# High and low parts of the feed-forward weights on two engines, another order of attention units and of the end chains

## Chip, cores, metric

One Trainium2 chip; the program runs on its 8 cores, with no communication between them. The metric is device microseconds of the slowest core, the median of the runs. A core has TensorE (matrix products), VectorE, ScalarE, GpSimd and SyncE (here it issues the transfers); the profile calls them PE (and PEld for the weight loads), DVE, ACT, POOL and SP.

## What is computed

One transformer block on x of 2048 tokens by 128 channels:

```python
x = x + layernorm(attention(layernorm(x)))   # 16 heads of 8 channels, rotary positions, causal
x = x + layernorm(ffn(layernorm(x)))

def ffn(x):                                  # D_HID = 512
    h = silu(tlin(x, w1, s1)) * tlin(x, w2, s2)
    h = gelu(tlin(h, h1, s1h))               # 512 x 512
    h = gelu(tlin(h, h2, s2h))               # 512 x 512
    return tlin(h, w3, s3)                   # tlin(x, w, s) = (x @ w.T) * s
```

All inputs are float32, and the products need more than one pass of a reduced type. So a matrix is split into a high part (the value rounded to the reduced type fp32r) and a low part (what is left), and three of the four products are added up (`PAIRS`, L47). The change touches where these parts of the feed-forward weights are made.

## The kernel before

**Work of a core.** Core c has the 256 tokens c, c + 8, ... as queries, in two row blocks j = 0 and j = 1 of 128. Keys and values of all tokens are made on every core (up to about 36 us). The heads stand in four groups g of four. A unit u is a pair (g, j), and `ORDER` (L59) lists the eight units. Because of the causal mask a unit of j = 0 is short (4 slots of 2 key tiles, 6 row maxima) and one of j = 1 long (8 slots, 14 row maxima).

**A unit's steps.** TensorE makes scores for the row maxima (L608, with a mask product L587 on the diagonal) in a ring of three PSUM banks, and VectorE reduces each bank (L1151). When all maxima of a unit are there, VectorE joins them (L1155), TensorE spreads them ("neg", L613) and VectorE writes them into the queries (L1162). Then each slot of the unit runs: score products (L657) in one of two pairs of banks, the exponential on ScalarE (`exponents`, L885), on the diagonal a cut by GpSimd (`cut`, L998), and the products with the values (`weighted`, L681). The unit's output is copied out (`o_copy`, L881), transposed on TensorE (L618) and divided by its row sums on VectorE ("norm", L1170 and L1172).

**End chain of a row block j.** After its four norms: transposition ("aturn", L622) and bias on VectorE (L1177), the output projection ("proj", L627, with the bias product L639), moments on VectorE (`norm_stats`, L1104), the inverse root on GpSimd (`y_root`, L1010), "ln1" (L1124 and L1127, and the moments of the sum), a root, "ln2" (L1138 for the feed-forward's input; L1141 makes `x1`, which only the last addition reads), "turn" (L630) and its high and low parts (L1188, L1190). The feed-forward starts when both row blocks are there: L757 (w1 and w2), L765 (h1, h2), L792 (w3), and a last layer norm.

**Parts of the weights.** w1 with w2, h1 and h2 are ten tiles of 128 x 512. `half` (L973) runs on GpSimd: an even n makes a high part (L995, a multiplication by 1 into fp32r), an odd one the low part (L991). They lie in memory of the first stage, so the first one of each matrix waits until that stage has read it.

**The order.** Each engine runs a fixed list. `schedule()` (L111) makes the four lists when the program is built: it keeps an estimated time of each engine (`t`), collects what TensorE could do next (`found`: a turn, a row maximum, a slot's scores, a slot's product with the values), and takes the one with the least `urgency` (L211), which is its possible start and a penalty from the weights `W` (L108). `later` holds steps of VectorE that wait for a root, `held` keeps turns back in one stretch, and where TensorE would be idle it puts in spare products on zeros (L582), which feed nothing. `fill` (L131) puts halves into GpSimd's list where they end in time; before, it is called ahead of each cut and ahead of a root. As the engines then run their lists in order and wait by semaphores, the times of the schedule decide only the order.

SyncE issues the transfers from one list, which the change doesn't touch: w1 and w2, h1 between copies of the keys, w3, then h2.

Of the kernel before, what the change touches and what calls it, by code (L numbers as in the profile page):

```python
# [58 lines left out]
ORDER = [(0, 0), (1, 0), (0, 1), (1, 1), (2, 1), (3, 1), (2, 0), (3, 0)]  # L59
# [48 lines left out]
W = (0.44, 0, 1.347, 9.872, 0.088, 1.757, 6.326, 0, 3, 0.309, 0.111)  # L108


def schedule():  # L111
# [5 lines left out]
    halves_from = 5.0  # L117
# [13 lines left out]
    def fill(until):  # L131
        nonlocal halves
        cost = 1.49 if halves % 2 == 0 else 1.28
        while halves < HALVES and max(t["pool"], halves_from) + cost <= until:
            t["pool"] = max(t["pool"], halves_from) + cost
            pool.append(("half", halves))
            halves += 1
            cost = 1.49 if halves % 2 == 0 else 1.28
        if halves == HALVES and ("w3", 0) not in pool and t["pool"] + 1.26 <= until:
            t["pool"] += 1.26  # L140
            pool.append(("w3", 0))
# [19 lines left out]

    while mx_at < len(FIRST):
# [10 lines left out]
    while pv < len(SLOTS) or turns or later:  # L173
# [6 lines left out]
        held = ("proj", 0) in dve and ("ln1", 0) not in dve  # L180
        if turns and not held:
            found.append((max(turns[0][0], free[ring % MRING]), "turn"))
# [28 lines left out]
        def urgency(f):  # L211
# [3 lines left out]
            waits = {"turn": W[0], "max": W[1] if t["dve"] < start + W[2] else W[3],  # L215
# [47 lines left out]
        elif kind == "st":  # L263
# [7 lines left out]
            act.append(("exp", st))  # L271
            if st in CUT_INDEX:
                fill(t["act"] + 0.3)
# [26 lines left out]
RING_TILES = _at  # L300
LN_COUNT = {e: n + 1 for n, e in enumerate(e for e in DVE_ORDER if e[0] in ("proj", "ln1"))}
# [3 lines left out]
def block_kernel(nc, x_in, own_in, pack_in, wo_in, cos_in, sin_in, maskb_in, bo_in, s3_in,  # L305
# [5 lines left out]
    with ctx:  # L311
# [78 lines left out]


# [405 lines left out]
        def _(act):  # L797
# [98 lines left out]

            for kind, n in ACT_ORDER:
                if kind == "exp":
                    exponents(n)
                else:  # L900
# [26 lines left out]
        def _(pool):  # L927
# [45 lines left out]
            def half(n):  # L973

                k, second = divmod(n, 2)
                parts, whole_w, loaded, at = ((w12_parts, w12, w12_loaded, 0) if n < W12_HALVES else
                                              (h1_parts, h1, h1_loaded, W12_HALVES) if n < W12_HALVES + H1_HALVES
                                              else (h2_parts, h2, h2_loaded, W12_HALVES + H1_HALVES))
                k -= at // 2
                if n == 0:  # L980
                    pool.wait_ge(xt_turned, NCH)
                if n == W12_HALVES:
                    pool.wait_ge(v_proj, NCH)
                    pool.wait_ge(q_proj, OWN)
# [357 lines left out]
```

## Time and profile before

| | |
|---|---|
| median of 3 runs | 130.15 us (130.12 to 130.16) |
| the profiled execution | 129.84 us |
| its span on the slowest core (core 5) | 128.1 us (cores 126.5 to 128.1) |
| granted TensorE clock, mean by core | 0.993 to 1.000 |
| PE / PEld busy | 120.0 / 84.8 us |
| DVE busy | 89.8 us |
| ACT busy | 68.1 us |
| POOL busy | 64.2 us |

The time is that of the whole execution; the span runs from the first to the last instruction on one core. Matrix products are pipelined and their ends are modelled, so a busy PE is not one at its peak. The stages: keys, queries and values to about 36 us, attention to about 98, end chains to about 107, feed-forward to the end. In the rows below, the chain of waits gives start, duration, engine, tile and line; the timeline gives start, duration, engine, line, operation, written and read tiles with their shapes, and in brackets the idle time before it and what ended it.

### The profile page before, as it was taken

How to read it: one execution, taken by the hardware profiler on the slowest of the kernel's cores; microseconds unless marked ns; L12 is line 12 of the kernel's file. 1: busy time of each engine (PE TensorE's matmuls, PEld its weight loads, DVE VectorE, ACT ScalarE, POOL GpSimd, SP SyncE). 2: the span in 40 equal slices, each digit the busy share in tenths (PEclk: the TensorE clock that was granted, in tenths of full speed). 3: DMA queues.
4: the chain of work that ended last, by engine and by line, in shares of the span. 5: the costliest groups of instructions: out<-in, count | busy, mean ns of one | idle time of the engine just before them, and what ended most of it. 6: DMA issues, size and time to landing. Idle time of an engine off the chain costs nothing.

```text
span 128.1 us, 3665 instructions; the slowest of 8 cores (126.5 to 128.1 us)
## 1 busy us (share of the span) xinstructions
PE 120.0 (94%) x1416; PEld 84.8 (66%) x1416; DVE 89.8 (70%) x225; ACT 68.1 (53%) x122; POOL 64.2 (50%) x116
## 2 busy tenths in 40 slices
PE   5999987999899999999999999999999998999970
PEld 2444476367666855577777767887776545999960
DVE  0364699689889999989988989897424575813142
ACT  1444176963873610695685486687776100849130
POOL 8567615503318699985974986913443150000011
PEclk9999999999999999999999999999999999999998
DMA  2899996354447888432220000000000000000001
GB/s 72 149 260 162 259 220 204 58 77 104 124 131 123 159 174 143 113 121 91 87 82 0 5 0 5 0 8 0 5 0 5 0 0 5 0 0 0 0 5 41
DMA packets 5490, 9.59 MB, mean 75 GB/s; under 512 B 865, under 2 KB 2402, under 8 KB 5282
## 3 DMA queue, kind: packets, MB, share of 16 engines
q1 hardware_dynamic: 5474, 9.36, 31.6%
q8 instruction: 12, 0.20, 0.6%
q14 instruction: 4, 0.03, 0.1%
HBM read 6.86 MB, written 0.13 MB: 55 GB/s over the span
## 4 chain that ended last, share of the span: by engine, by line
PE 70%; DMA 7%; DVE 7%; ACT 5%; issue 4%; SPq 2%; POOLq 1%; POOL 0%; DVEq 0%; ACTq 0%
PE PS L681 14%; PE PS L608 12%; PE PS L657 9%; PE PS L765 9%; DMA X<-in_x 7%; PE PS L582 7%; ACT PR L892 5%; PE PS L587 4%; PE PS L534 3%; PE PS L757 3%; PE PS L613 2%; PE PS L575 2%; DVE K L1094 1%; DVE K L1085 1%; DVE K L1102 1%
## 5 line engine op out<-in xcount | busy, mean ns | idle before, releaser
L1151 DVE TENSOR_REDUCE mpart<-PS 128x1 f32<-128x512 f32 x80 | 50.1, 684 | 3.4 <-PE PS L608 3.0
L892 ACT ACTIVATE PR<-PS 128x1024 f32<-128x1024 f32 (+3 forms) x48 | 36.5, 812 | 19.3 <-PE PS L657 19.2
L608 PE MATMUL PS<-KP,QB 64*128 64x512 f32 x80 | 32.3, 523 | 0.1
L1004 POOL TENSOR_SCALAR_AFFINE_SELECT PR<-PR 128x64 f32<-128x64 f32 x64 | 14.6, 258 | 19.0 <-ACT PR L892 19.0
L657 PE MATMUL PS<-QB,KP 64*128 64x256 f32 (+3 forms) x192 | 22.1, 281 | 0.6 <-ACT PR L892 0.2
L582 PE MATMUL PS<-warm 128*128 128x512 bf16 x76 | 20.3, 402 | 1.4 <-POOL warm L928 1.4
L657 PEld LDWEIGHTS PS<-QB,KP 64*128 64x128 f32 x192 | 18.7, 185 | 4.1 <-ACT PR L892 2.8
L681 PE MATMUL PS<-PR,values 128*32 128x128 f32 (+7 forms) x768 | 21.3, 246 | 0.0
L681 PEld LDWEIGHTS PS<-PR,values 128*32 128x32 f32 x768 | 15.9, 109 | 5.1 <-issue 3.2
L1010 POOL TENSOR_TENSOR rstd<-var,nhalf 128x1 f32<-128x1 f32 x6 | 3.5, 587 | 24.6 <-DVE var L1110 24.6
L608 PEld LDWEIGHTS PS<-KP,QB 64*128 64x128 f32 x80 | 12.4, 189 | 4.6 <-issue 1.6
L582 PEld LDWEIGHTS PS<-warm 128*128 128x128 bf16 x76 | 7.6, 103 | 9.9 <-issue 2.7
L995 POOL TENSOR_SCALAR h_high<-h 128x512 fp32r<-128x512 f32 x8 | 11.9, 1493 | 0.0
L943 POOL TENSOR_TENSOR Klow<-K,Khigh 128x512 fp32r<-128x512 f32 x4 | 5.1, 1271 | 11.9 <-ACT Khigh L815 11.9
L991 POOL TENSOR_TENSOR h_low<-h,h_high 128x512 fp32r<-128x512 f32 x8 | 10.2, 1281 | 0.6
L587 PE MATMUL PS<-maskb 64*128 64x512 bf16 x32 | 10.4, 386 | 0.1
L1034 DVE BATCH_NORM_STATS2 stats<-X 128x6 f32<-128x128 f32 x16 | 3.5, 278 | 6.7 <-DMA X<-in_x 6.7
L534 PE MATMUL PS<-XT,pack 128*128 128x512 f32 x16 | 7.8, 611 | 0.1
L827 ACT ACTIVATE XN<-X,nmr,rstd 128x128 f32<-128x128 f32 x12 | 5.1, 484 | 4.6 <-DVE nmr L1048 4.6
L906 ACT ACTIVATE silu<-PS,pack 128x256 f32<-128x256 f32 x4 | 1.9, 475 | 9.2 <-PE PS L757 9.2
L948 POOL MEMSET KP<- 128x2048 f32 x3 | 5.4, 1803 | 1.4 <-DVE XN L1051 1.4
L938 POOL TENSOR_TENSOR rstd<-var,nhalf 128x4 f32<-128x4 f32 x4 | 4.0, 1012 | 3.1 <-DVE var L1041 2.9
(119 smaller groups left out, 175.2 us busy)
## 6 DMA issues: line engine op xcount, KB each, us to landing
h<-in_h SPq DMA_DIRECT2D x8, 256.0 KB, 2.7
X<-in_x SPq DMA_DIRECT2D x4, 256.0 KB, 8.1
cos<-in_cos SPq DMA_DIRECT2D x4, 256.0 KB, 8.9
sin<-in_sin SPq DMA_DIRECT2D x4, 256.0 KB, 8.1
KP<-Khigh SPq DMA_DIRECT2D x8, 128.0 KB, 3.8
w<-in_w SPq DMA_DIRECT2D x1, 512.0 KB, 7.4
KP<-Khigh SPq DMA_DIRECT2D x8, 64.0 KB, 2.3
KP<-Klow SPq DMA_DIRECT2D x4, 128.0 KB, 4.2
```

Of the source, the lines that this page charges most:

```text
L534: last = nc.tensor.matmul(PS[:, bank_of(k) + a, :], const("wk")[:, a * C:(a + 1) * C], XT[:, cols_of(k)], start=True, stop=True)
L582: nc.tensor.matmul(PS[:, bank, :], warm[:, 0:P], warm[:, :], start=True, stop=True)
L587: nc.tensor.matmul(ring_tile(n), maskb[rows, 0:P], maskb[rows, P:], start=True, stop=False)
L608: last = nc.tensor.matmul(tile, queries, KP[rows, g, c * CH:(c + 1) * CH], start=(c < t), stop=True)
L657: last = nc.tensor.matmul(PS[:, SBANK + PAIRS_G * (s % SRING) + p, at:at + blocks * PAIR_COLS], KP[rows, g, kt * P:(kt + 1) * P], QB[rows, ...
L681: last = nc.tensor.matmul(PS[SLOT * h:SLOT * (h + 1), OB, q0:P], values[:, first:first + SLOT], weights, start=(kt == 0), stop=(kt == HBLO ...
L765: return nc.tensor.matmul(PS[:, bank + m, 0:ROWS], weights[w][:, k, m * P:(m + 1) * P], inputs[x][:, k, :], start=(k == 0 and n == 0), sto ...
L892: nc.scalar.activation(PR[:, s % PRING, :, :, :].rearrange("p m (k b) c -> p (m k) (b c)", k=KPS)[:, :, 0:width], PS[:, bank:bank + PAIRS_ ...
L991: nc.gpsimd.tensor_tensor(parts[1][:, k, :], whole_w[:, k, :], parts[0][:, k, :], ALU.subtract).then_inc(w_split, 1)
L995: nc.gpsimd.tensor_scalar(parts[0][:, k, :], whole_w[:, k, :], 1.0, None, ALU.mult).then_inc(w_high, 1)
L1004: nc.gpsimd.affine_select(out=edge, in_=edge, pattern=[[0, PAIRS_G], [0, PAIR], [CORES, STEP]], base=CORES - 1, channel_multiplier=-1, com ...
L1151: nc.vector.tensor_reduce(dst, tile, AX.X, ALU.max).then_inc(ring_used, 1)
```

## The change

- ScalarE makes the ten high parts (`high_part`, a copy into fp32r), each placed behind an exponential by `fill`, at most one in a call; `fill` is now called after every exponential. `second_from` keeps the parts of h2 from starting before 32 us of the schedule's time, which counts from unit 0's neg. GpSimd keeps the ten low parts, each waiting for its high part.
- `ORDER`: the units of j = 1 now stand second to fifth, and three short units stand last.
- Turns are sorted by a `level`, which has its own penalty, and `held` now keeps turns back from proj 0 to ln2 0 (before: to ln1 0). `W` has new values.
- `x1` of row block 0 is made after the list of VectorE (`shifted(0)`), and the wait between the two instructions of a norm counts norms in their order.

```diff
-ORDER = [(0, 0), (1, 0), (0, 1), (1, 1), (2, 1), (3, 1), (2, 0), (3, 0)]
+ORDER = [(0, 0), (0, 1), (1, 1), (2, 1), (3, 1), (1, 0), (2, 0), (3, 0)]
...
-W = (0.44, 0, 1.347, 9.872, 0.088, 1.757, 6.326, 0, 3, 0.309, 0.111)
+W = (0.266, 0, 4.517, 10.751, 0.094, 1.525, 8.466, 0, 4, 0.187, 0.106, 0.221)
...
-    halves_from = 5.0
+    halves_from, second_from = 5.0, 32.0
+    high_end = 0.0
...
     def fill(until):
-        nonlocal halves
-        cost = 1.49 if halves % 2 == 0 else 1.28
-        while halves < HALVES and max(t["pool"], halves_from) + cost <= until:
-            t["pool"] = max(t["pool"], halves_from) + cost
-            pool.append(("half", halves))
+
+        nonlocal halves, high_end
+        highs = 1
+        while halves < HALVES:
+            if halves % 2 == 0:
+                start = max(t["act"], halves_from if halves < W12_HALVES + H1_HALVES else second_from)
+                if not highs or start > t["act"] + 0.01:
+                    break
+                highs = 0
+                t["act"] = start + 0.65
+                high_end = t["act"] + hop
+                act.append(("high", halves // 2))
+            else:
+                start = max(t["pool"], high_end)
+                if start + 1.28 > until and (start > until or halves < HALVES - 1):
+                    break
+                t["pool"] = start + 1.28
+                pool.append(("half", halves))
             halves += 1
-            cost = 1.49 if halves % 2 == 0 else 1.28
...
+    def level(e):
+        if e[0] == "norm":
+            last = any(f[1] == ("norm", norm_before(0)) for f in turns)
+            return 1 if ORDER[e[1]][1] == 1 else 0 if last else 2
+        return 0 if e[1] == 0 or e[0] == "turn" else 1
...
-        held = ("proj", 0) in dve and ("ln1", 0) not in dve
+        held = ("proj", 0) in dve and ("ln2", 0) not in dve
         if turns and not held:
+            turns.sort(key=lambda f: (level(f[1]), f[0]))
             found.append((max(turns[0][0], free[ring % MRING]), "turn"))
...
-            waits = {"turn": W[0], "max": W[1] if t["dve"] < start + W[2] else W[3],
+            waits = {"turn": (0.0, W[11], W[0])[level(turns[0][1])] if turns else 0.0, "max": W[1] if t["dve"] < start + W[2] else W[3],
                      "st": W[4] if t["act"] < start + W[5] else W[6], "pv": W[7] if st - pv >= W[8] else W[9]}
...
             act.append(("exp", st))
+            fill(t["act"] + 0.3)
             if st in CUT_INDEX:
-                fill(t["act"] + 0.3)
...
+NORM_COUNT = {e[1]: n + 1 for n, e in enumerate(e for e in DVE_ORDER if e[0] == "norm")}
...
+        def weight_rows(n):
+
+            if n < W12_HALVES // 2:
+                return w12_parts, w12, n
+            n -= W12_HALVES // 2
+            return (h1_parts, h1, n) if n < H1_HALVES // 2 else (h2_parts, h2, n - H1_HALVES // 2)
...
+            def high_part(n):
+
+                parts, whole_w, k = weight_rows(n)
+                if n == 0:
+                    act.wait_ge(xt_turned, NCH)
...
+                if whole_w is w12:
+                    act.wait_ge(w12_loaded, 16)
+                else:
+                    act.wait_ge(h1_loaded if whole_w is h1 else h2_loaded, 16 * (k + 1))
+                nc.scalar.activation(parts[0][:, k, :], whole_w[:, k, :], ACT.Copy).then_inc(w_high, 1)
...
             def half(n):
...
+                parts, whole_w, k = weight_rows(n // 2)
...
-                if second:
-                    pool.wait_ge(w_high, n // 2 + 1)
-                    nc.gpsimd.tensor_tensor(parts[1][:, k, :], whole_w[:, k, :], parts[0][:, k, :],
-                                            ALU.subtract).then_inc(w_split, 1)
-                else:
-                    pool.wait_ge(loaded, 16 * (k + 1) if n >= W12_HALVES else 16)
-                    nc.gpsimd.tensor_scalar(parts[0][:, k, :], whole_w[:, k, :], 1.0, None,
-                                            ALU.mult).then_inc(w_high, 1)
+                pool.wait_ge(w_high, n // 2 + 1)
+                nc.gpsimd.tensor_tensor(parts[1][:, k, :], whole_w[:, k, :], parts[0][:, k, :],
+                                        ALU.subtract).then_inc(w_split, 1)
...
+            def shifted(j):
+                dve.wait_ge(shift_ready, OWN - j)
+                nc.vector.tensor_scalar(x1[:, j, :], Xown[:, j, :], shift[:, j:j + 1], None,
+                                        ALU.subtract).then_inc(x1_ready, 1)
...
-                        dve.wait_ge(shift_ready, OWN - j)
-                        nc.vector.tensor_scalar(x1[:, j, :], Xown[:, j, :], shift[:, j:j + 1], None,
-                                                ALU.subtract).then_inc(x1_ready, 1)
+                        if j:
+                            shifted(j)
...
-                    dve.wait_ge(rec_ready, u + 1)
+                    dve.wait_ge(rec_ready, NORM_COUNT[u])
...
             for e in DVE_ORDER[len(FIRST):]:
                 entry(e)
+
+            shifted(0)
```

## Rows read from the trace of the kernel before

**Rows 1.** Busy time of each engine by stretch (number of instructions), clock, transfers.
```profile
52.41:90.51 38.10, 37.74 (x689) 28.96 (x685) 33.69 (x60) 26.32 (x35) 26.89 (x47) 1.00 0.12 39
90.51:97.96 7.45, 7.16 (x196) 5.45 (x194) 2.44 (x15) 5.35 (x10) 3.64 (x16) 1.00 0.02 4
97.96:107.47 9.51, 9.11 (x45) 4.35 (x44) 6.31 (x29) 1.56 (x2) 2.34 (x4) 1.00 0.00 0
```

**Rows 2.** Chain of waits in order of time, from unit 1's neg on.
```profile
40.65 0.37 PE PS L613 x2
...
49.77 0.24 PE PS L613 x2
...
79.70 0.37 PE PS L613 x2
...
85.21 0.37 PE PS L613 x2
...
89.68 0.37 PE PS L613 x2
...
90.59 1.03 ACT PR L892
...
93.63 0.45 PE PS L657 x4
94.16 1.03 ACT PR L892
...
97.46 0.50 PE PS L681 x29
...
98.22 0.22 PE PS L582
...
107.47 3.22 PE PS L757 x24
```

**Rows 3.** Groups by form: number, busy us, mean ns of one, idle before.
```profile
L995 POOL TENSOR_SCALAR h_high<-h 128x512 fp32r<-128x512 f32 x8 | 11.9, 1493 | 0.0
...
L815 ACT ACTIVATE Khigh<-K 128x512 fp32r<-128x512 f32 x4 | 2.5, 627 | 1.3 <-DVE K L1102 1.2
```

**Rows 4.** Issues of h1 and h2: ns least, median, most; first and last start.
```profile
L492 SPq DMA_DIRECT2D h<-in_h x8: 328/328/566, 27.5 to 63.7; - x8
```

**Rows 5.** VectorE's reductions of score banks (L1151) in one stretch: busy us, number.
```profile
36.18:90.51 54.33, 46.39 (x74) 1.00 0.31 73
```

**Rows 6.** Timeline: unit 7's neg, the end chains, and a root at the end.
```profile
90.09 0.42 DVE L1162 SCALAR_TENSOR_TENSOR QB<-PS,QB 128x256 fp32r<-128x256 f32 x1 [0.70 <-PE PS L613]
...
97.72 0.19 DVE L1172 TENSOR_TENSOR AT<-PS,rec 128x32 f32<-128x32 f32 x1
...
98.26 0.35 DVE L1177 TENSOR_SCALAR aT<-PS,pack 128x128 f32<-128x128 f32 x1 [0.35 <-PE PS L622]
...
99.01 0.19 DVE L1172 TENSOR_TENSOR AT<-PS,rec 128x32 f32<-128x32 f32 x1
...
100.78 0.34 DVE L1177 TENSOR_SCALAR aT<-PS,pack 128x128 f32<-128x128 f32 x1
...
101.35 0.38 PE L627 MATMUL PS<-wo,aT 128*128 128x128 f32 x2
...
102.55 0.63 POOL L1010 TENSOR_TENSOR rstd<-var,nhalf 128x1 f32<-128x1 f32 x1 [1.02 <-DVE var L1110]
...
103.57 0.35 DVE L1124 SCALAR_TENSOR_TENSOR Xown<-PS,rstd,Xown 128x128 f32<-128x128 f32 x1
...
104.87 0.58 POOL L1010 TENSOR_TENSOR rstd<-var,nhalf 128x1 f32<-128x1 f32 x1 [0.60 <-DVE var L1110]
...
106.30 0.34 DVE L1138 TENSOR_SCALAR yn<-Xown,mv,rstd 128x128 f32<-128x128 f32 x1
...
124.99 0.63 POOL L1010 TENSOR_TENSOR rstd<-var,nhalf 128x1 f32<-128x1 f32 x1 [0.34 <-DVE var L1110]
...
125.76 0.35 DVE L1259 SCALAR_TENSOR_TENSOR yn<-yn,rstd,x 128x128 f32<-128x128 f32 x1 [0.28 <-POOL rstd L1010]
```

## Prediction before the run

> **What bounds the kernel now.** I read the stages first [rows 1]. In the long attention stretch, 52.41 to 90.51, TensorE is busy for 37.74 of 38.10 us, VectorE for 33.69, ScalarE for 26.32 and GpSimd for 26.89: the two engines between which the change moves work are the two with room. After the last row maximum the picture turns over: from 97.96, where the last product with the values ends, to 107.47, where the feed-forward starts, ScalarE and GpSimd are nearly idle, and TensorE's 9.11 us are mostly the spare products that `schedule()` puts into gaps.
>
> Then the chain of waits in order of time [rows 2]. Its "neg" products (L613) mark the units: neg 1 at 40.65, neg 2 at 49.77, neg 5 at 79.70, neg 6 at 85.21, neg 7 at 89.68. So three intervals, in which one long unit's maxima run beside another long unit's slots, take 79.70 - 49.77 = 29.93 us; two short units' maxima take 5.51 and 4.47. Once the maxima are over, a short unit's slots take 94.16 - 90.59 = 3.57, each time with TensorE waiting 1.03 for the first exponential. No GpSimd work stands on this chain: its high and low parts are not what the attention waits for. The stretch from 97.96 to 107.47 is one dependent chain for each of the two row blocks (j = 1 and j = 0), and both are in it together.
>
> **High parts to ScalarE.** Ten instructions of 1.49 us leave GpSimd, 14.9 us; its ten low parts stay; ScalarE takes ten copies of the shape of its Khigh copies, 0.63 each, 6.3 us [rows 3]. What GpSimd gains buys nothing by itself. ScalarE has the time: 11.8 us idle between 52.41 and 90.51 [rows 1]. But each copy stands in order between two exponentials, and the score products two slots on wait for the exponential behind it (two banks): that is what queues behind it, on ScalarE and then on TensorE. Bounds: nothing, if all ten fall where ScalarE waits for scores anyway, to 6.3 us, if all are on the path. A gain is excluded, as no cut is on the chain. In the rows ScalarE stands on the path only where the chain waits for an exponential, mostly the first of a unit, and has 30% idle time to catch up, so I stay near the lower end: **+0.25**, not half of one copy.
>
> The new wait for loads on ScalarE costs nothing: the last of h1 and h2 is issued at 63.7 [rows 4] and SyncE's queue is not touched. `second_from` is 32 us from the schedule's zero, which lies at unit 0's neg, near 36.2 (where the maxima of unit 1 start), so h2's first high part comes near 68. If a load were late, every exponential behind it would stand. The low part's wait for its high part now points to ScalarE. Behind it on GpSimd stand cuts, and behind those the products with the values; the schedule counts with the copy's end, and GpSimd has 14.9 us less to do, so I cost it at nothing, at most at a copy's 0.63 each time it is late.
>
> **The order of the units.** Before, unit 1 is short; after, units 1 to 4 are long and 5 to 7 short. Neg 1 now follows 16 maxima instead of 8 (both counts hold the two maxima of the next unit that go first). 74 maxima took 46.39 us [rows 5], 0.627 each, so neg 1 comes 8 x 0.627 = 5.0 later, near 45.7. The same three long intervals put neg 4 near 45.7 + 29.93 = 75.6, where before neg 5 stood at 79.70. From there both orders have one long unit's slots and two short units to go; before that took 97.96 - 79.70 = 18.26. After, one short unit more is left. It costs between 3.57 (slots alone) and 5.51 (beside the first short unit's maxima); I take 4.47, a short unit's maxima beside another unit's slots, which is its usual company. The attention ends at 75.6 + 18.26 + 4.47 = 98.3, **+0.37** against 97.96, between -0.5 and +1.4. The new `W` and levels change which of several possible steps comes first; no row prices that, and I leave it to the same bounds: a step put too early costs at most the 1.03 of one such wait, one put better gains one of the two seen.
>
> **The end chains.** The last long unit, (3, 1), is now fourth from the end, so j = 1's chain (four normalisations, turn, projection, two layer norms, turn) can run beside three short units. It fits: TensorE has two waits of 1.03 there [rows 2], and from 90.51 on VectorE is busy for 2.44 of 7.45 us [rows 1]. `held` in turn keeps a turn of the other block out from proj 0 to ln2 0. What is left at the end is j = 0's chain alone. Step by step, each taken where nothing else was in between [rows 2, 6]:
> - copy of the last output, transposition and normalisation: 97.96 to 99.20, 1.24;
> - turn and bias: from 97.91 to 98.61 (taken on j = 1), 0.70;
> - projection: 101.12 to 101.73, 0.61;
> - moments and root: 101.73 to 103.18, 1.45;
> - root to VectorE: 125.62 to 125.76, 0.14;
> - sum, moments, root: 103.57 to 105.45, 1.88; root to VectorE again 0.14;
> - ln2, transposition, high part, first product: 106.30 to 107.47, 1.17.
>
> Together 7.33 against 9.51, -2.18. The difference is what j = 0 waited for on VectorE and TensorE while j = 1's instructions went first. Spare products still fill the gaps, and one that overshoots holds the chain for about 0.2 [rows 2]; I allow two, +0.4: **-1.78**. Bounds: -2.18 to 0 (j = 1's chain not done in time, it meets j = 0's as before). `shifted(0)` moves behind the chain at no cost: VectorE waits there for the silu anyway, and only the last instructions read its result. If that cover were gone it would cost its one instruction. The rec_ready count follows the new order and adds no wait.
>
> **Sum.** +0.25 + 0.37 - 1.78 = -1.16 on the profiled execution's 129.84 (its span is 128.1), that is 128.7. That execution lies 0.31 under the median of the runs shown, 130.15; carried over: 130.15 - 1.16 = **129.0**.
>
> **Rivals.**
> *A, the copies bite (slower).* The schedule sets a copy behind an exponential without asking whether the next one is urgent. Every copy on the path costs 0.63. For: TensorE is busy for 99% of the long stretch [rows 1], so a stall there is not made up. Against: 11.8 us of idle ScalarE. It decides from the second copy or third on ((1.16 + 0.25) / 0.63 = 2.2). With half of the ten on the path: 5 x 0.63 - 0.25 = +2.9, 131.9.
> *B, VectorE is the bound (no change).* If j = 1's instructions come ahead of the last maxima, neg 7 slips by them: about half of the 6.31 us that VectorE works in the end chains [rows 1], 3.2, and four normalisations of two short instructions, the product among them 0.19 [rows 6], near 0.37 each and 1.5 together. Neg 7's update on VectorE, which ends at 90.09 + 0.42 = 90.51, would end at 95.2. From the scores of unit 7 to the end of the attention it is 97.96 - 93.63 = 4.33 [rows 2]: 99.5. With the end chain of 7.33 + 0.4 that makes 107.2 against 107.47, and with the copies 130.1. For: VectorE has 88% in the long stretch, and its maxima come at an even pace. Against: `urgency` gives a maximum no penalty and j = 1's steps 0.221, so they go mostly where no maximum is ready. By the Trainium skill ("Perfetto Trace Analysis", Identifying the Most-Contended Engine) TensorE is not judged by its matmul time but by its weight loads, and the engine with the highest occupancy is the one to relieve; weight loads fill 28.96 of 38.10 us here, so by that rule it is VectorE, and a change that takes nothing from it gives what B gives. The trace so far leans the other way, as the chain runs through TensorE.
> *C, the end is not shortened (slower).* Unit 4's last slots come so late that j = 1's chain ends with j = 0's: the end stays at 9.51 and the other terms remain, +0.62, 130.8. For: the slots run one to two units behind the maxima. Against: the three short units' 3 x 3.57 = 10.7 us are longer than the whole end chain was.
> *D, all goes well.* The additional short unit at its lower price (-0.90), copies free (-0.25), no spare product in the way (-0.4): 127.4.
>
> **How the numbers follow.** Forecast 0.46, within 0.8 of 129.0; A 0.15, B 0.12, C 0.10, D 0.17. Two in ten may lie outside: below 127.0 little of D, above 131.4 most of A. B's and C's times are inside; the forecast's own range is 128.2 to 129.8. A difference of 0.2% (0.26 us) is about what a measurement can tell from none. Faster: the forecast 0.45, D 0.17, and small parts of B (0.05), C and A (0.02 each): 0.71. Same: 0.08, most of it B. Slower: A 0.12, C 0.07, B 0.02: 0.21.
>
> **What would show it.** Right: GpSimd without the 1.49 us group and ten copies of 0.63 on ScalarE; neg 1 near 45.7 and neg 4 near 75.6; the last L681 product ending near 98.5; 7.3 to 7.8 us from there to the first L757 product, with no j = 1 instruction on VectorE in between. Wrong: a chain that goes through the copies or through waits of L657 for exponentials inside the long units (A), neg 7 later than 92 with VectorE without gaps (B), j = 1's moments after the last L681 product (C). A later end of the attention by more than 2 us would make the prediction wrong whatever the end chain does.

## The result, and the profile after

The changed kernel took 131.44 us (median), the one before 130.16 on the same chip: 1.0102 times as long, 95% interval 1.0083 to 1.0122. It is slower by 1.3 us, where the forecast was 1.2 faster. The profiled execution took 131.98, with a span of 130.1. Medians are over all executions, ratios and intervals over those outside a slower state that some executions fall into, of the kernel before as well.

What follows compares stretches on the cores' own timelines, between starts of TensorE's products: the first of neg 0 and the last of neg 7, that and the last product with the values (0.2 ahead of its end), that and the first of the feed-forward. They agree to 0.1 us on most cores, while the start of neg 0 itself moves between 33.6 and 36.1 from core to core. Where cores differ, the table gives the range.

| kernel | to neg 7 | to the last product with values | to the feed-forward | sum |
|---|---|---|---|---|
| before | 54.5 | 8.0 | 9.7 | 72.2 |
| after | 53.3 | 11.5 to 12.0, mostly 11.75 | 8.75 | 73.5 to 74.0, mostly 73.8 |

Line numbers of after: L642 neg, L686 scores, L710 products with the values, L651 turn of the outputs, L668 and L656 bias and projection, L786 the feed-forward's first products, L942 the new copies, L1033 the low parts, L1060 the scaling of w3, L1167 the first layer norm's sum, L1214 the normalisation, L1230 and L1232 the last turn's two parts. First the groups of ScalarE and GpSimd (busy us, mean ns, idle before), which answer to [rows 3]:

```profile
L942 ACT ACTIVATE h_high<-h 128x512 fp32r<-128x512 f32 x8 | 5.1, 635 | 0.0
...
L1033 POOL TENSOR_TENSOR h_low<-h,h_high 128x512 fp32r<-128x512 f32 x8 | 10.2, 1280 | 6.4 <-ACT h_high L942 6.4
```

The 1.49 us group is gone from GpSimd and the copies take 0.635 each, as costed. Now the stages, which answer to [rows 1] (the columns are those of that view):

```profile
55.61:89.73 34.12, 34.08 (x636) 26.48 (x636) 30.71 (x56) 25.00 (x38) 17.30 (x39) 1.00 0.11 34
89.73:100.96 11.23, 10.53 (x247) 7.94 (x246) 3.79 (x21) 7.46 (x13) 6.22 (x24) 1.00 0.01 3
100.96:109.54 8.58, 7.50 (x36) 3.48 (x36) 5.45 (x23) 1.56 (x2) 2.33 (x4) 1.00 0.00 0
```

From the last maximum to the last product with the values it is 11.23 where it was 7.45; the end chain is 8.58 where it was 9.51. The chain of waits, to set beside [rows 2], says what stands there:

```profile
45.68 0.27 PE PS L642 x2
...
75.04 0.37 PE PS L642 x2
...
88.90 0.41 PE PS L642 x2
...
91.85 0.99 ACT PR L921
92.89 0.82 ACT PR L921
...
94.16 0.26 PE PS L651
...
94.85 1.14 PE PS L710 x57
95.99 0.61 issue
96.60 0.25 PE PS L710 x6
96.85 0.59 PE PS L686 x8
97.45 0.41 PE PS L668 x2
97.86 0.42 PE PS L656 x2
...
99.38 0.64 PE PS L710 x32
...
100.64 1.15 DVE Xown L1167
...
102.79 0.20 DVE AT L1214
...
108.67 0.30 DVE XT_high L1230
108.99 0.29 DVE XT_low L1232
109.28 0.21 DVE XT_high L1230
109.54 3.23 PE PS L786 x24
```

Four things are to be seen. Neg 1 at 45.68 and neg 4 at 75.04 are near the forecast 45.7 and 75.6; as neg 0 starts 0.5 later on this core (35.8) than on the one of the rows before (35.3), they came 0.5 and 1.1 earlier against it. Behind neg 7 (earlier than before) two waits for ScalarE remain, but the turn and projection of j = 1 (94.16, 97.45, 97.86) do not lie in them: they are links of the chain. Inside the products of slot 43 TensorE stands for 0.61 and the profile names nothing that it waits for. And in the end a j = 1 instruction, the sum of the first layer norm, takes 1.15 us ahead of j = 0's last normalisation, and j = 1's last turn (108.67, 108.99) goes ahead of j = 0's.

### The profile page after: what moved, and what is told of

Read it like the earlier page. It is cut to its first block, busy times and chain, and to the rows that moved or that the text cites. A ratio compares the mean times of both kernels' runs of the same rounds, so it can differ in the third digit from the quotient of the medians.

```text
span 130.1 us, 3666 instructions; the slowest of 8 cores (128.7 to 130.1 us)
## 1 busy us (share of the span) xinstructions
PE 121.7 (93%) x1415; PEld 84.7 (65%) x1415; DVE 90.4 (69%) x225; ACT 73.6 (57%) x132; POOL 49.8 (38%) x106
## 4 chain that ended last, share of the span: by engine, by line
PE 84%; DVE 7%; issue 4%; ACT 2%; POOL 1%; POOLq 1%; DVEq 0%; ACTq 0%
PE PS L710 14%; PE PS L637 14%; PE PS L611 13%; PE PS L686 10%; PE PS L794 9%; PE PS L563 6%; PE PS L616 4%; PE PS L786 2%; ACT PR L921 2%; PE PS L642 2%; PE PS L604 2%; PE PS L592 2%; PE PS L554 1%; DVE K L1140 1%; PE PS L573 1%
## 5 line engine op out<-in xcount | busy, mean ns | idle before, releaser
L921 ACT ACTIVATE PR<-PS 128x1024 f32<-128x1024 f32 (+3 forms) x48 | 37.2, 813 | 16.3 <-PE PS L686 16.1
L686 PE MATMUL PS<-QB,KP 64*128 64x256 f32 (+3 forms) x192 | 23.1, 286 | 0.2
L710 PE MATMUL PS<-PR,values 128*32 128x128 f32 (+7 forms) x768 | 22.0, 246 | 0.6 <-issue 0.6
L611 PE MATMUL PS<-warm 128*128 128x512 bf16 x75 | 21.1, 422 | 1.4 <-POOL warm L977 1.4
L686 PEld LDWEIGHTS PS<-QB,KP 64*128 64x128 f32 x192 | 18.3, 185 | 3.4 <-ACT PR L921 2.0
L710 PEld LDWEIGHTS PS<-PR,values 128*32 128x32 f32 x768 | 15.7, 109 | 6.6 <-issue 4.9
L637 PEld LDWEIGHTS PS<-KP,QB 64*128 64x128 f32 x80 | 12.8, 189 | 4.8 <-DVE mpart L1193 2.4
L1033 POOL TENSOR_TENSOR h_low<-h,h_high 128x512 fp32r<-128x512 f32 x8 | 10.2, 1280 | 6.4 <-ACT h_high L942 6.4
L616 PE MATMUL PS<-maskb 64*128 64x512 bf16 x32 | 9.9, 386 | 0.1
L992 POOL TENSOR_TENSOR Klow<-K,Khigh 128x512 fp32r<-128x512 f32 x4 | 5.1, 1276 | 11.8 <-ACT Khigh L844 11.8
L1033 POOL TENSOR_TENSOR w_low<-w,w_high 128x512 fp32r<-128x512 f32 x2 | 2.6, 1281 | 10.4 <-ACT w_high L942 10.4
```

The costliest lines, as they stand in the source:

```text
L611: nc.tensor.matmul(PS[:, bank, :], warm[:, 0:P], warm[:, :], start=True, stop=True)
L616: nc.tensor.matmul(ring_tile(n), maskb[rows, 0:P], maskb[rows, P:], start=True, stop=False)
L637: last = nc.tensor.matmul(tile, queries, KP[rows, g, c * CH:(c + 1) * CH], start=(c < t), stop=True)
L686: last = nc.tensor.matmul(PS[:, SBANK + PAIRS_G * (s % SRING) + p, at:at + blocks * PAIR_COLS], KP[rows, g, kt * P:(kt + 1) * P], QB[rows, ...
L710: last = nc.tensor.matmul(PS[SLOT * h:SLOT * (h + 1), OB, q0:P], values[:, first:first + SLOT], weights, start=(kt == 0), stop=(kt == HBLO ...
L921: nc.scalar.activation(PR[:, s % PRING, :, :, :].rearrange("p m (k b) c -> p (m k) (b c)", k=KPS)[:, :, 0:width], PS[:, bank:bank + PAIRS_ ...
```

## The experiments

All times below are medians, ratios against the kernel before on the same chip. The edits are cut to the lines that matter, and `...` marks a cut. The stretches of all runs, in the order of the table above (what each run changes stands below):

| run | to neg 7 | to last values | to feed-forward | sum | us | ratio, interval |
|---|---|---|---|---|---|---|
| e1 | 52.8 | 10.9 to 12.8 | mostly 8.8 | 72.5 to 74.0 | 130.86 | 1.0057, 1.0033 to 1.0081 |
| e7 | 52.8 | 10.9 to 11.8 | 8.8 | 72.5 to 73.3 | 131.24 | 1.0067, 1.0038 to 1.0097 |
| e5 | 56.1 | 8.0 | 9.7 | 73.8 | 131.63 | 1.0111, 1.0084 to 1.0138 |
| e3 | 52.4 | mostly 11.3 | mostly 9.5 | 73.2 to 74.3 | 131.39 | 1.0100, 1.0040 to 1.0160 |
| e4 | 56.5 | 8.0 | 11.3 | 75.9 | 133.52 | 1.0243, 1.0201 to 1.0285 |
| e8 | 53.3 | 10.2 to 11.0 | 9.7 | 73.2 to 74.1 | 131.31 | 1.0104, 1.0072 to 1.0136 |
| e2 | 53.3 | 11.5 to 11.8 | 8.05 | 72.8 to 73.1 | 131.11 | 1.0071, 1.0037 to 1.0104 |
| e6 | 54.5 | 9.8 to 10.2 | 8.8 to 11.6 | 73.1 to 76.3 | 133.57 | 1.0288, 1.0257 to 1.0319 |
| e11 | 54.5 | 9.8 to 10.5 | 8.8 to 9.3 | 73.1 to 74.1 | 131.45 | 1.0096, 1.0072 to 1.0120 |
| e9 | 54.5 | 8.9 | 9.1 to 10.8 | 72.5 to 74.2 | 131.82 | 1.0133, 1.0112 to 1.0154 |
| e12 | 54.5 | 8.9 | 7.6 | 71.0 | 129.17 | 0.9923, 0.9899 to 0.9946 |
| e10 | 53.3 | 10.9 to 11.8 | 7.65 | 71.9 to 72.8 | 130.19 | 1.0015, 0.9996 to 1.0035 |
| e15 | 53.3 | 11.2 to 11.6 | 7.65 | 72.2 to 72.6 | 130.38 | 1.0012, 0.9990 to 1.0033 |
| e14 | 53.3 | 11.2 to 11.6 | 8.75 | 73.3 to 73.6 | 131.40 | 1.0086, 1.0057 to 1.0114 |
| e13, e16, e17 | 53.3 | 10.9 to 11.1 | 8.75 | 72.9 to 73.1 | 131.33, 130.90, 131.39; one run each | |
| e18 | 53.3 | 11.4 to 11.9 | 8.75 | 73.4 to 74.0 | 131.61; one run | |

**The copies.** e1 shrinks each copy to one column; it leaves the high parts out, and TensorE reads the low parts in their place. e7 gives the high parts back to GpSimd inside after's lists. e5 puts the copies into the kernel before, and places GpSimd's low parts and the scaling of w3 anew between its cuts.

```
e1:  -nc.scalar.activation(parts[0][:, k, :], whole_w[:, k, :], ACT.Copy)
     +nc.scalar.activation(thin[:, n:n + 1], whole_w[:, k, 0:1], ACT.Copy)
...
e7:  +ACT_ORDER = [e for e in ACT_ORDER if e[0] != "high"]
     +nc.gpsimd.tensor_scalar(parts[0][:, k, :], whole_w[:, k, :], 1.0, None, ALU.mult)   # in half(), ahead of the low part
...
e5:  +_lows = {7: [1, 3, 5], 15: [7, 9, 11], 23: [13, 15], 28: [17], 29: [19], 31: ["w3"]}   # behind which cut
...
     +for _n, _s in {0: 4, 1: 8, 2: 10, 3: 12, 4: 16, 5: 18, 6: 20, 7: 25, 8: 27, 9: 29}.items():
     +    ACT_ORDER.insert(ACT_ORDER.index(("exp", _s)) + 1, ("high", _n))
...
```

> The changed kernel with its four lists as they are, but ScalarE copies one column of each weight tile instead of 512, into a tile of its own; GpSimd's low parts keep their size and subtract the tile from itself, and TensorE reads them in place of the high parts: so the high parts are left out. If the copies between the exponentials delay the attention (rival A), ten times some 0.45 us leave ScalarE: the attention ends 1.5 to 3 us earlier and the kernel takes 128.5 to 130. If the order in which slots and maxima stand is what counts, ScalarE only waits longer: within 0.5 us of the changed kernel's 131.4, and the interval from unit 7's neg to the last product with the values stays near 12 us.

> The changed kernel with its lists, but the high parts made by GpSimd right in front of each low part, as before the change. If the copies on ScalarE cost 1.2 us and GpSimd has the room (38% busy in the changed kernel), the stretch from unit 0's neg to the feed-forward falls from 73.8 to 72.5 to 73: 130.0 to 130.7. If GpSimd's longer pairs (2.8 us instead of 1.3) then hold cuts up, the gain is lost in late cuts: 131 to 132.

> The kernel before with its own lists for TensorE and VectorE and its own unit order; only the ten high parts go to ScalarE, each behind an exponential, and GpSimd keeps the low parts. In the changed kernel, leaving the copies out took 1.2 us from the stretch from unit 0's neg to the feed-forward (73.8 to 72.6 on most cores). If a copy in front of an exponential costs by itself, this kernel is slower than before by 0.6 to 1.5 us: 130.7 to 131.6, stretch 72.8 to 73.7 against 72.2. If the copies cost only in the changed list, where slots come late, it stays within 0.3 us of 130.1.

e1 and e7 agree: without copies neg 7 comes 0.5 earlier and the best cores stand at 72.6, against 73.8. About 0.8 of that difference is TensorE's unexplained wait, which after has on all eight cores, e7 on four and e1 on three; it gets its own runs below. In e5 neg 7 comes 1.5 later. Its chain on the slowest core:

```profile
44.45 0.62 ACT w_high L925
45.08 0.71 ACT PR L904
...
64.62 0.62 ACT h_high L925
65.24 0.92 ACT PR L904
...
76.28 0.63 ACT h_high L925
...
80.88 1.25 POOL h_low L1016
82.12 0.42 POOL PR L1025 x2
82.54 0.36 POOL h_low L1016
```

Three copies are links, each ahead of an exponential (L904) that TensorE waits for. Neg 4, at 72.43, is already 1.4 late against neg 0, and up to there no GpSimd work of the list is a link; the two low parts ahead of cuts (L1025) come later and with the third copy add about 0.1 (on cores 0 and 3, just as late, the first two copies alone are links, and no low part). So copies do have a price of their own in the list of before, as the first of the two theories had it, and the sum of 73.8 is at its upper end. In after's list, where no copy is a link, they cost a third of that.

**Order and weights.**

```
e3:  ORDER as before, the rest as after
...
e4:  +W = (0.44, 0, 1.347, 9.872, 0.088, 1.757, 6.326, 0, 3, 0.309, 0.111, 0.44)
```

> The changed kernel with the unit order of before; the schedule is run again with the new weights and levels, the copies stay on ScalarE. If three short units last is what costs, the interval from unit 7's neg to the last product falls from 12.1 to 8 to 9 us, and the kernel takes 128.5 to 129.5. If the new weights cost (they place row maxima ahead of slots), the list still leaves eleven slots' scores behind unit 7's neg and the interval stays at 11 to 12.5: 130.5 to 131.5, less 0.8 for the scaling of w3, which comes earlier in this list.

> The changed kernel with the schedule's weights of before (0.44 for the new twelfth one), new unit order, copies on ScalarE. Its list leaves eight slots behind unit 7's neg, as before the change, and eleven in the changed kernel. If the weights cost, the interval from that neg to the last product is 8.5 to 9.5 us, and the kernel takes 129 to 130. If the unit order costs whatever the weights, the neg itself comes later by what the interval gains, and the kernel stays at 130.6 to 131.5 (0.8 of the fall would be the scaling of w3, which comes earlier here).

The two halves don't separate. The lists that `schedule()` writes leave the scores of 8 slots behind neg 7 in the kernel before and in e4, and of 11 in after and in e3: it is the weights that do this, in either order. With the old weights in the new order the maxima come 3.3 us later and the end grows to 11.3. The order of the units alone can't be priced by them.

**j = 1's steps.** e8 has after's order and weights, high parts on GpSimd, w3 early, but j = 1's turn and projection and the whole end as before.

```
+PE_ORDER[PE_ORDER.index(("pv", 46)):] = [("pv", 46), ("norm", 6), ("pv", 47), ("aturn", 1), ("fill", 1, 48), ("norm", 7),
+    ("fill", 1, 48), ("proj", 1), ("fill", 1, 48), ("aturn", 0), ("bias", 0), ...
...
```

> The lists of the changed kernel with the high parts back on GpSimd, w3 scaled right behind the last low part, and j = 1's turn and projection moved behind the last products with the values, where the kernel before had them, with its spare products and its order of VectorE's end. So it has the new order of the units and weights, and neither copies on ScalarE nor reordered end chains. Without copies the stretch from neg 7 to the last product with the values took 11.0 us, in the kernel before 8.0. Theory 'j = 1's steps stand on TensorE's path': they take 0.26 + 0.83, so it falls to about 9.9. Rival 'the list itself leaves three slots more behind neg 7, and the steps fit into waits': it stays at 10.8 to 11. Either way the end chain is that of before, 9.7, so from neg 0 to the feed-forward's first product 72.4 (52.8 + 9.9 + 9.7) or 73.5, against 72.2 before: 130.3 or 131.5 us.

On the four cores without the unexplained wait it is 10.2, where e7's have 10.9 to 11.0, and those of e10, where w3 stands as here, 10.9: the steps cost 0.7 to 0.8 of their 1.1 on TensorE, between what the two theories expected (9.9, and 10.8 to 11). For the most part they do not fit into waits. Neg 7 came at 53.3 and not 52.8, as in e10: with the high parts on GpSimd, w3 ahead of the last cuts costs 0.5 there.

**The end chains.** e2 moves the scaling of w3 in after; e6 gives the kernel before a reordered end; e11, e9 and e12 mend it step by step.

```
e2:  +POOL_ORDER.insert(POOL_ORDER.index(("half", HALVES - 1)) + 1, ("w3", 0))
e6:  DVE: norm 2 to 5, aturn 1, proj 1, norm 0, norm 1, ln1 1, norm 6, ln2 1, norm 7, aturn 0, turn 1, proj 0, ...
e11: -("norm", 6), ("fill", 1, 48), ("norm", 7), ("fill", 1, 48), ("aturn", 0)
     +("norm", 6), ("fill", 2, 48), ("norm", 7), ("fill", 7, 48), ("aturn", 0)
e9:  DVE: ..., proj 1, norm 6, ln1 1, norm 7, aturn 0, ln2 1, proj 0, ln1 0, turn 1, ln2 0, turn 0; spare products in each gap
e12: DVE: ..., proj 1, norm 6, norm 7, sum 1, aturn 0, ln1 1, proj 0, ln2 1, ln1 0, turn 1, ln2 0, turn 0
```

> The changed kernel with one move on GpSimd: the scaling of w3 stands right behind the last low part instead of between the first two roots of the end. If the 1.15 us of the first ln1 sum (0.35 before) is the two-input instruction of VectorE waiting while GpSimd's scaling runs, that sum takes 0.35 again, unit 7's norm is no longer late, and the end chain from the last product with the values shrinks from 8.6 to 7.8: 130.6 to 130.8. If the sum is long for another reason, or the chain waits elsewhere, no change: 131.4.

The end fell by 0.7. In after GpSimd scales w3 while VectorE adds j = 1's projection to its input, in e2 it doesn't (GpSimd and VectorE of after, then VectorE of e2):

```profile
100.38 1.27 POOL L1060 TENSOR_TENSOR w<-w,s 128x512 f32<-128x512 f32 x1
100.64 1.15 DVE L1167 SCALAR_TENSOR_TENSOR Xown<-yb,rstd,Xown 128x128 f32<-128x128 f32 x1
...
105.81 0.35 DVE L1167 SCALAR_TENSOR_TENSOR Xown<-PS,rstd,Xown 128x128 f32<-128x128 f32 x1 [0.65 <-POOL rstd L1048]
```
```profile
100.17 0.34 DVE L1169 SCALAR_TENSOR_TENSOR Xown<-yb,rstd,Xown 128x128 f32<-128x128 f32 x1
```

The 1.15 ends 0.14 after the scaling; alone it is 0.34, and the same sum for j = 0, whose input lies in PSUM, takes 0.35. By the Trainium skill ("SBUF — State Buffer", Who interferes with whom) a VectorE instruction with two SBUF inputs contends with a GpSimd instruction that reads SBUF; yb and Xown are two such inputs, and the trace agrees, at 0.8 us.

> The kernel before with only the end lists rewritten by hand: the norms, turn, projection, first layer norm and turn of row block 1 run beside the slots of the last two short units, the copy of unit 5's output stands one exponential earlier on ScalarE, one root stands between two cuts, and both x1 come behind the chain; unit order, weights, maxima and high parts are those of before. If the step of the prediction on the end chains holds (7.3 to 7.8 us left when row block 0 is alone), the last product with the values ends 0 to 0.5 us later and the chain behind it falls from 9.5 to about 8: 128.5 to 129.2, ratio 0.988 to 0.993. If the added steps of TensorE push the last slots by as much as they save at the end, as the changed kernel suggests, it stays at 129.9 to 130.5.

> The run with the ends alone, with 7 spare products more: one more between the last product with the values and norm 7 and six more behind norm 7, where TensorE stood idle for 1.57 us. Theory 'the idle TensorE let its granted clock fall to 0.50 from about 99 to 109': all cores stay at 1.00 and the end takes 8.7 on each of them, as on the two cores that had kept it; 73.0 from neg 0 to the feed-forward, about 130.9 us. Rival 'the fall has another cause': cores at 0.50 with ends of 10.2 to 11.6 again, 133.5.

e6 was the worst of the end's versions, in large part by TensorE's clock: its two cores that kept the clock stand at 73.1, the others at 74.6 to 76.3. Its core 0 (stages of 2 us; the third number from the end is the granted clock):

```profile
98.00:100.00 2.00, 1.21 (x33) 0.84 (x33) 0.38 (x3) 0.48 (x2) 1.82 (x7) 0.93 0.03 8
100.00:102.00 2.00, 1.78 (x36) 1.21 (x36) 1.46 (x9) 0.93 (x2) 0.11 (x2) 0.50 0.00 0
...
108.00:110.00 2.00, 2.00 (x6) 0.76 (x5) 0.68 (x3) 0.00 (x0) 0.55 (x1) 0.51 0.00 0
110.00:112.00 2.00, 1.89 (x10) 0.73 (x7) 0.07 (x1) 0.00 (x0) 0.00 (x0) 1.00 0.04 8
```

Just ahead of the fall TensorE had waited 0.79 at the start of slot 45's products, for a cut that stood on GpSimd behind j = 1's root (the root waited 0.96 for VectorE). Cores 0 and 5 fell to 0.50, that is 1.2 GHz, right behind this wait, and stayed there for about 10 us. Cores 2, 3, 4 and 6 fell later, for 3 to 4 us, behind a second wait of 1.57 that stands behind norm 7; cores 1 and 7, with both waits, stayed at 1.00. The added spare products of e11 were expected to keep all cores at 1.00, and did not: the first wait lies ahead of them, and behind it seven of eight cores fell. But they filled the second wait, no core fell there, and all were back by 102: the end is 8.8 to 9.3, against 10.2 to 11.6 on e6's cores that fell.

> The kernel before with the end chains alone reordered, as in the run with the ends alone, but with spare products in every gap of the end, the first root behind the last cut, norm 7 not behind the second layer norm of j = 1, and j = 1's last turn in the gap before j = 0's ln2. Theory 'the end chains are a gain of their own, and the copies and the order of the units lose it': neg 0 to neg 7 stays 54.5, neg 7 to the last product with the values 8.9 to 9.1 (8.0 and j = 1's 1.1), the end 7.3 to 7.6; 70.8 to 71.2 against 72.2, so 128.8 to 129.2 us, at a granted clock of 1.00 in the end. Rival 'the steps only move from the end into the attention': 72.0 to 72.4, within 0.2 us of before.

With the root behind the last cut the middle stretch is 8.9, as expected, but the end 9.1, and 10.8 on two cores. TensorE and VectorE of core 1:

```profile
98.43 0.81 PE L601 MATMUL PS<-warm 128*128 128x512 bf16 x3
100.65 0.30 PE L641 MATMUL PS<-pack,AT 128*128 128x128 f32 x1 [1.41 <-DVE AT L1193]
```
```profile
98.96 0.35 DVE L1148 SCALAR_TENSOR_TENSOR Xown<-yb,rstd,Xown 128x128 f32<-128x128 f32 x1 [0.38 <-POOL rstd L1029]
...
100.10 0.17 DVE L1191 RECIPROCAL rec<-PS 128x4 f32<-128x4 f32 x1
```

Norm 7's transposition ended at 98.59; its reciprocal ran at 100.10, behind j = 1's sum and moments: 1.5 us. On cores 0 and 7 the clock then fell as well: it was 0.50 to 0.68 in stages of 2 us between 102 and 106.

> The old order with the new end, with j = 1's first layer norm taken apart: its sum behind norm 7, its moments behind the copy of j = 0's turn, its second layer norm in the wait for j = 0's root. In the run before it, norm 7 stood on VectorE from 98.57 to 100.10 behind j = 1's sum and moments while TensorE was idle for 1.41 us. Theory 'the end chains are a gain, and what ate it was norm 7 behind j = 1's layer norm': neg 0 to neg 7 54.5, neg 7 to the last product with the values 8.9, the end 7.6 to 7.8 at a granted clock of 1.00 on all cores; 71.1 against 72.2, so about 128.9 us. Rival 'the end has a floor near 9, whatever goes first': 72.2 to 72.5, no gain.

e12 came out as expected, to 0.1 us in each stretch, on all eight cores. TensorE goes on without a gap, and norm 7 is first on VectorE:

```profile
99.69 0.81 PE L601 MATMUL PS<-warm 128*128 128x512 bf16 x3
100.44 0.30 PE L641 MATMUL PS<-pack,AT 128*128 128x128 f32 x1
```
```profile
99.89 0.18 DVE L1192 RECIPROCAL rec<-PS 128x4 f32<-128x4 f32 x1
...
100.22 0.35 DVE L1148 SCALAR_TENSOR_TENSOR Xown<-yb,rstd,Xown 128x128 f32<-128x128 f32 x1
```

This version, the kernel before with neither copies nor a new order of the units, beats both kernels: 129.17 against 130.09.

**TensorE's wait inside slot 43.** e14 moves slot 45's scores between the products of slots 41 and 42; e13, e16, e17 and e18 change one call of spare products near the start, from 3 to 11, 5, 8 and 1. The run of 64 products holds all of slots 40 to 43, 16 each; the expectation of e13 says slots 42 and 43.

```
e14: +PE_ORDER.remove(("st", 45)); PE_ORDER.insert(PE_ORDER.index(("pv", 42)), ("st", 45))
e13: -warm_up(3)
     +warm_up(11)
```

> The changed kernel with eight spare products more near its start, far ahead of unit 0's neg; nothing else. Theory 'TensorE runs out of instructions at a fixed place of its stream, while it takes the 64 short products of slots 42 and 43 faster than new ones come': the wait inside slot 43's products moves with the count, from 6 products left to 14 left. Rival 'it waits for data (a cut, an exponential, a bank)': it stays at 6 left.

> The changed kernel with the scores of slot 45 moved from behind the products of slot 43 to between those of slots 41 and 42. Theory 'instructions run out in the long run of short products': with scores in between, which take longer for each instruction, the wait of 0.34 to 0.89 us shrinks or goes; neg 7 to the last product with the values falls from 11.5 to 12.1 to about 11.2 on all cores, 130.8 us. Rival 'a wait for data': the wait stays where it was, or shows at the moved scores as a wait for an exponential, and the stretch does not fall.

> The changed kernel with two spare products more near its start. Theory 'the wait sits at a fixed count of TensorE's instructions': it is seen with 8 products of slot 43 left, on most cores, 0.34 to 0.89 us. Rival 'any change of the start shifts the timing and it goes, or it stays at 6 left': no wait, or 6 left.

> The changed kernel with five spare products more near its start. Fixed count: 11 products of slot 43 left, perhaps shorter or on fewer cores than with two, since eight made it go. Rival: no wait, or 6 left.

> The changed kernel with two spare products fewer near its start. Fixed count: 4 products of slot 43 left, on all cores as in the changed kernel. Rival: no wait, or 6 left.

TensorE's products of slots 40 to 43 on core 0, of after, of e8 (j = 1's turn, one product, moved from ahead of them to behind), of e18 and of e13:

```profile
93.82 1.21 PE L710 MATMUL PS<-PR,values 128*32 128x128 f32 x58
95.64 0.25 PE L710 MATMUL PS<-PR,values 128*32 128x16 f32 x6 [0.61 <-issue]
```
```profile
93.38 1.21 PE L725 MATMUL PS<-PR,values 128*32 128x128 f32 x59
94.95 0.25 PE L725 MATMUL PS<-PR,values 128*32 128x16 f32 x5 [0.36 <-issue]
```
```profile
93.97 1.22 PE L710 MATMUL PS<-PR,values 128*32 128x128 f32 x60
95.71 0.24 PE L710 MATMUL PS<-PR,values 128*32 128x16 f32 x4 [0.53 <-issue]
```
```profile
95.08 1.23 PE L710 MATMUL PS<-PR,values 128*32 128x128 f32 x64
```

One product fewer ahead of it, and 5 are left instead of 6; two fewer, and 4 are left, on all eight cores. So the wait sits at a fixed place of TensorE's instruction stream, behind its first 1153 products, and not at a datum. With 2 products more, a step of 0.09 is all that is left of it, on seven cores and at the place expected, 8 left; with 5 or 8 more nothing shows at 11 or 14 left. It needs, then, both the place and the time at which TensorE gets there: some 58 short products in 1.2 us ahead of it. Without it the changed kernel stands at 72.9 to 73.1 instead of 73.8.

e14, which breaks up the run, has the wait on three cores still, at the same count: the four products of slot 45's scores now stand ahead, and 10 are left instead of 6. There the 32 products of slots 42 and 43 take longer (core 1, then core 0, which has no wait):

```profile
95.69 0.88 PE L712 MATMUL PS<-PR,values 128*32 128x64 f32 x32
```
```profile
95.21 0.60 PE L712 MATMUL PS<-PR,values 128*32 128x64 f32 x32
```

On the other five the wait is gone, but half of the gain is lost again (11.2 to 11.3 instead of 10.9).

That TensorE is short of instructions there fits all of this, and the trace's transfers bear it out. In the span of a run lie 12 of the kind "instruction" with 16,384 bytes each, one for every 250 or so of TensorE's 3038 recorded instructions in after; no other engine has that many. After's core 0 has one, 1.28 us long, that starts at 92.95 (the view runs from 92.9 to 95.7):

```profile
q8 instruction: 1, 0.02, 2.9%
```

In the twelve versions that hold this place (after, e1, e2, e7, e8, e10, e13 to e18; 96 cores) 42 cores wait. On each of these TensorE came to the place (the start of the product ahead of it) 0.4 to 1.25 us after that transfer's end, and went on 1.2 to 1.6 us after it; on each of the other 54 it came 1.3 us or more after it. The trace does not name the engine that a transfer is for, and no run moved a transfer alone. The Trainium skill ("Runtime: NRT & Kernel Launch", Instruction fetch mechanics) has instructions arrive in blocks of 256, each fetched while the one before is worked off, with the cost of a crossing mostly hidden. The trace agrees with the size of the blocks; here the crossing showed, with 0.26 to 0.89 us.

**The change mended.** e10: e7 with w3 early and j = 1's last turn in the gap ahead of j = 0's second layer norm; e15: with e14's move too.

```
+DVE_ORDER.remove(("turn", 1))
+DVE_ORDER.insert(DVE_ORDER.index(("ln2", 0)), ("turn", 1))
```

> The changed kernel with three things put right: the high parts back on GpSimd, w3 scaled right behind the last low part, and j = 1's last turn moved to the gap before j = 0's second layer norm. Theory 'three separate costs, which add up': 1.2 for the copies, 0.75 for w3, 0.65 for the turn, so from neg 0 to the feed-forward 73.8 - 2.6 = 71.2, the end 7.3 to 7.5, and 128.9 to 129.2 us. Rival 'the new order of the units keeps what it costs, the end chain has its own floor': not below 72.2, no gain on the kernel before.

> The mended version of the changed kernel (high parts on GpSimd, w3 early, j = 1's turn in the gap before the second layer norm) with the same move of slot 45's scores. There three of eight cores had the wait, at 72.5 to 72.7 from neg 0 to the feed-forward, the others 71.9, the kernel before 72.2. Theory 'the wait is all that the mended version lacks': 71.9 on all cores, about 129.7 us. Rival 'breaking the run costs the next exponential more than the wait did': 72.5 or more.

The end came to 7.65, 0.4 less than in e2, by the turn's new place. Both versions are level with the kernel before (1.0015 and 1.0012, the intervals hold 1). On its five cores without the wait e10's sum is 71.9, 0.7 more than the theory's: 0.5 by w3's new place on GpSimd, and 0.2 as the turn gave 0.4 instead of 0.65. e15 has the wait on one core instead of three, and pays 0.3 for the broken run on all. By the time, the rival was right: in this list the new order and j = 1's steps take back what the end gives.

## Why the prediction was wrong

*Copies, +0.25.* About right: 72.9 to 73.1 (e13, e16, e17) against 72.6 for e7's cores without the wait, +0.4. Rival A's mechanism did not decide: no copy is a link of after's chain. It is real all the same: in e5, in the list of before, three copies are links and cost most of 1.5.

*Order of the units, +0.37.* Right as far as it can be told, together with the new weights, which no run separates from it. e8 without the wait stands at 53.3 + 10.2, less the 0.5 for w3's place 63.0, against 62.5 before: about +0.4.

*"It fits: TensorE has two waits of 1.03 there."* This failed. I costed j = 1's turn and projection at nothing in the attention and named the waits as their cover. Two waits are there (91.85, 92.89), but the turn came right behind the second (94.16), and the projection where TensorE had none (97.45). e8 priced them: +0.7 to 0.8.

*A wait that I had not foreseen at all:* TensorE's, inside slot 43, +0.8 on most cores (11.75 against the 10.9 of e13 and e17). Nothing in the rows of before showed it, as there no list put 64 such products in a row at that place.

*End chains, -1.78.* The mechanism and the size of j = 0's own chain were right: 7.33 + 0.4 forecast, 7.4 measured in e12 from the last product's end (99.02 to 106.44). After took 8.58. The step that failed is "what is left at the end is j = 0's chain alone": w3's scaling, which GpSimd now does last, stretched j = 1's sum by 0.8 in front of norm 7 (0.7 in e2), and j = 1's last turn went ahead of j = 0's (0.4 in e10). I named no j = 1 instruction on VectorE in between as the sign of the right reading; there were nine.

The sum by what was measured: 0.4 + 0.4 + 0.75 + 0.85 - 0.95 = +1.45, and 73.8 - 72.2 = 1.6. By the runs' medians it is 1.28; they go by the slowest core and include the start.

Rival B fell: neg 7 came 1.3 earlier against neg 0, not later, with VectorE at 30.71 of 34.12 us. The Trainium skill's rule ("Perfetto Trace Analysis", Identifying the Most-Contended Engine), cited there, would have given no change; 1.0102 is not that. Rival C gave 130.8 because j = 1's slots would come too late. They didn't: its last normalisation ends at 93.49, 7.5 us ahead of the attention's end. But the sign that C named, j = 1's moments behind the last product with the values, did show (101.97), as j = 1's steps stood in the way of the attention and then of the end. The forecast's own sign of being wrong showed too: the attention ended at 100.96 instead of 97.96, 2.5 us later against neg 0.

## What to carry to other kernels

Work that is moved from a chain's end into a dense stretch is not free because the stretch has waits: take each wait, see what already fills it, and whether the moved step's input is ready by then; otherwise cost the step in full. When two chains are pulled apart, list on each engine, GpSimd's leftovers too, what still stands between the links of the one that ends last; e12 differs from e9 by one layer norm put behind norm 7, and that is 1.5 us of the end. Where an engine stands and the profile names nothing that it waits for, count its instructions up to that place and look at the instruction transfers. And price an end chain alone before copies, order and weights change with it: here the one part that was worth having lay under three that cost more.

## What the runs showed of the hardware

A wait of TensorE at a fixed count of its instructions, 0.26 to 0.89 us, that no semaphore explains, stood wherever TensorE came to that place less than 1.25 us after the end of a 16,384-byte instruction transfer (42 of 96 cores), and nowhere else; two spare products more near the kernel's start left 0.09 of it. A fall of the granted clock to 0.50 followed waits of 0.8 us (e6, e11), 1.57 us (e6) and 1.4 us (e9), on some cores and not on others with the same waits; why on these is open. In e6 and e9 it made the end chain 1.5 to 2.8 us longer, in e11, with spare products behind the wait, 0.1 to 0.6, and the stretch ahead of it 0.4 to 0.7. One core of e1 and one of e3 fell as well, 2 to 3 us behind waits of 0.6 and 0.5; each has the highest sum of its run. A VectorE sum with both inputs in SBUF took 1.15 instead of 0.34 us beside a GpSimd product of 1.27.
